# The context of an attention block loaded per batch, interleaved with x, in place of two halves

## The diff under test

The context is loaded in four pieces of 128 KB in place of two of 256 KB, each directly behind the x of its batch in the same queue. Each piece has its own semaphore, and each batch waits for its own piece.

```diff
-        ld_cx = [sem(f"ld_cx{h}") for h in range(HALVES)]
+        ld_cx = [sem(f"ld_cx{b}") for b in range(B)]
...
-            sp.dma_start(x[:, tok(0), :], x_in[:, tok(0), :]).then_inc(ld_x[0], 16)
-            sp.dma_start(x[:, tok(1), :], x_in[:, tok(1), :]).then_inc(ld_x[1], 16)
-            sp.dma_start(cx[:, 0:HT, :], ctx_in[:, 0:HT, :]).then_inc(ld_cx[0], 16)
+            for b in range(2):
+                sp.dma_start(x[:, tok(b), :], x_in[:, tok(b), :]).then_inc(ld_x[b], 16)
+                sp.dma_start(cx[:, tok(b), :], ctx_in[:, tok(b), :]).then_inc(ld_cx[b], 16)
             sp.dma_start(wa[:, :, :], wa_in).then_inc(ld_wa, 16)
             for b in (2, 3):
                 sp.dma_start(x[:, tok(b), :], x_in[:, tok(b), :]).then_inc(ld_x[b], 16)
-            sp.dma_start(cx[:, HT:TILES, :], ctx_in[:, HT:TILES, :]).then_inc(ld_cx[1], 16)
+                sp.dma_start(cx[:, tok(b), :], ctx_in[:, tok(b), :]).then_inc(ld_cx[b], 16)
...
-                if b % 2 == 0:
-                    dve.wait_ge(ld_cx[b // 2], 16)
+                dve.wait_ge(ld_cx[b], 16)
```

## The program it belongs to

```python
def aft_block(x, pos_encod):            # x: layernormed, pos_encod: the context
    emb = x + pos_encod
    q, k, v = emb @ wq + bq, emb @ wk + bk, emb @ wv + bv
    ek, ew = exp(k - max_k), exp(w - max_w)        # w: banded position bias
    y = sigmoid(q) * (ew @ (ek * v)) / (ew @ ek)
    a = layer_norm(y @ wo + bo + emb, gamma, beta)
    return layer_norm(relu(a @ w1 + b1) @ w2 + b2 + a, gamma, beta)

x = x + tanh(g_xattn) * aft_block(layernorm(x), ctx_1024)
x = x + tanh(g_ffn) * moe(layernorm(x))            # top 2 of 8 experts, SiLU-gated
```

## Where the time went without the edit

| | us |
|---|---|
| median of 3 runs | 129.2 |
| lowest and highest run | 129.14, 130.38 |
| profiled execution, its own time | 128.76 |
| span of the profiled execution | 127.0 |
| TensorE busy (share of the span) | 116.0 (91%) |
| VectorE busy | 101.2 (80%) |
| GpSimd busy | 77.9 (61%) |
| ScalarE busy | 73.8 (58%) |

### Its profile

The page is one execution under the profiler, slowest core; times in us unless marked ns, Lnnn a source line. Parts: engine busy times, 40 slices in busy tenths (PEclk is TensorE's granted clock), DMA queues, the critical chain, the costliest instruction groups (busy, mean ns, idle before and its releaser), DMA issues.

```text
span 127.0 us, 2031 instructions
## 1 busy us (share of the span) xinstructions
PE 116.0 (91%) x588; PEld 95.5 (75%) x588; DVE 101.2 (80%) x275; ACT 73.8 (58%) x152; POOL 77.9 (61%) x78
## 2 busy tenths in 40 slices
PE   6739899998999999999999999999979999999950
PEld 4438778976899699887888887888848888887740
DVE  0779759979949937898879897768999539879993
ACT  0416888857947897637497855717543633945320
POOL 0458029980059622393999997493949509699920
PEclk9976999999999999999999999999999999999999
DMA  4899302662000000000099100000000099100022
GB/s 108 257 350 379 130 0 45 207 150 100 0 0 0 0 5 0 0 0 3 18 288 319 49 0 0 0 0 0 0 0 5 18 292 295 64 3 5 0 83 83
DMA packets 5947, 10.34 MB, mean 81 GB/s; under 512 B 928, under 2 KB 1952, under 8 KB 5936
## 3 DMA queue, kind: packets, MB, share of 16 engines
q1 hardware_dynamic: 5072, 9.47, 23.7%
q10 hardware_dynamic: 864, 0.74, 1.9%
HBM read 9.65 MB, written 0.56 MB: 80 GB/s over the span
## 4 chain that ended last, share of the span: by engine, by line
PE 66%; DVE 13%; POOL 7%; issue 4%; DMA 4%; ACT 2%; POOLq 1%; SPq 1%; DVEq 0%; ACTq 0%
PE bank L765 14%; PE bank L767 13%; PE bank L766 13%; POOL hid_lo L342 7%; PE bank L840 6%; PE bank L854 6%; DMA cx<-ctx_in 4%; PE bank L776 4%; DVE y L449 3%; PE bank L852 2%; PE bank L808 2%; POOLq L146 1%; ACT n L637 1%; DVE pall L549 1%; DVE chosen L514 1%
## 5 line engine op out<-in xcount | busy, mean ns | idle before, releaser
L342 POOL TENSOR_TENSOR hid_lo<-hid,hid_hi 128x512 fp32r<-128x512 f32 x31 | 44.5, 1458 | 14.6 <-ACT hid_hi L626 13.2
L698 ACT ACTIVATE hid<-bank 128x512 f32<-128x512 f32 (+1 forms) x33 | 18.9, 579 | 15.3 <-PE bank L767 9.8
L532 DVE TENSOR_TENSOR hid<-hid,bank 128x512 f32<-128x512 f32 (+1 forms) x33 | 21.3, 666 | 8.0 <-PE bank L767 5.6
L765 PE MATMUL bank<-xfT_hi,ex_hi 128*128 128x512 f32 x64 | 25.7, 402 | 0.9 <-DVE hid L532 0.9
L626 ACT ACTIVATE hid_hi<-hid 128x512 fp32r<-128x512 f32 (+1 forms) x33 | 19.2, 613 | 11.2 <-DVE hid L532 9.7
L766 PE MATMUL bank<-xfT_lo,ex_hi 128*128 128x512 f32 x64 | 25.1, 392 | 0.0
L767 PE MATMUL bank<-xfT_hi,ex_lo 128*128 128x512 f32 x64 | 25.0, 391 | 0.0
L318 POOL TENSOR_TENSOR rstd<-ve,mhalf 128x2 f32<-128x2 f32 x16 | 11.2, 700 | 20.6 <-DVE ve L397 20.1
L325 POOL TENSOR_TENSOR ex_lo<-raw,ex_hi 128x512 fp32r<-128x512 f32 (+1 forms) x16 | 16.7, 1066 | 6.0 <-ACT ex_hi L626 6.0
L557 DVE TENSOR_TENSOR acc<-acc,pall 128x512 f32<-128x512 f32 (+1 forms) x17 | 16.6, 976 | 0.7
L765 PEld LDWEIGHTS bank<-xfT_hi,ex_hi 128*128 128x128 f32 x64 | 12.0, 188 | 4.5 <-DVE hid L532 1.6
(11 more groups left out here) (103 smaller groups left out, 199.1 us busy)
## 6 DMA issues: line engine op xcount, KB each, us to landing
pall<-p_dram SPq DMA_DIRECT2D x16, 256.0 KB, 6.2
raw<-experts_in SPq DMA_DIRECT2D x8, 384.0 KB, 5.1
x<-x_in SPq DMA_DIRECT2D x4, 128.0 KB, 4.0
cx<-ctx_in SPq DMA_DIRECT2D x2, 256.0 KB, 5.6
w<-w_in SPq DMA_DIRECT2D x2, 256.0 KB, 5.9
pos<-pos_in ACTq DMA_DIRECT2D x1, 256.0 KB, 5.5
wa<-wa_in SPq DMA_DIRECT2D x1, 256.0 KB, 5.8
out<-acc ACTq DMA_DIRECT2D x1, 256.0 KB, 2.0
```

The costliest lines, as they stand in the source:

```text
L342: pool.tensor_tensor(hid_lo[:, s, :], hid[:, s, :], f32(hid_hi[:, s, :]), ALU.subtract).then_inc(hidlo_done, 1)
L532: dve.tensor_tensor(hid[:, u % HID_SLOTS, cut], hid[:, u % HID_SLOTS, cut], bank[H2_BANK[u % 2]][:, cut], ALU.mult).then_inc(hid_done, 1)
L698: act.activation(hid[:, u % HID_SLOTS, cut], bank[H1_BANK[u % 2]][:, cut], ACT.Silu).then_inc(silu_done, 1)
L765: pe.matmul(dst, w_hi, m_hi, start=first, stop=False)
```

## On the chip

New time over old: 1.0088, so slower.

| | us |
|---|---|
| before, median of 8 executions (lowest, highest) | 129.28 (129.14, 130.45) |
| after, median of 8 executions (lowest, highest) | 130.59 (130.28, 131.13) |
| ratio after to before, 95% interval | 1.0088, 1.0052 to 1.0123 |
| profiled execution after, its own time and span | 130.58, 128.9 |

A forecast was written before the change was run, and what follows sets the result against it. The wait for the first context was taken to bound the kernel. Batch 1's transposes moving from 8.76 to about 8.6 us would gain about 0.2 us: 129.2 - 0.2 = 129.0 us, range 128.0 to 129.9 us.

The forecast's parts named there:

- what bounds the kernel: Before batch 1's transposes at 8.76 us: the wait for the first context, issued at 1.70 us and landing 5.32 us later.
- the order of VectorE: In VectorE's program, batch 1's statistics run ahead of batch 0's normalization, so a later x of batch 1 is waited for.
- the landing of x of batch 1: At the kernel's start: if bytes set the pace, this x lands half way, near 5.3 us, instead of by 4.02.
- the terms of the sum: After x lands: statistics 0.97, normalization 0.60, addition 0.42 us, ending at 7.3 us; then batch 1, transposes about 8.6 us.
- the case that x came early: x of batch 1 near 4.5 us: transposes about 1 us earlier, higher clock about 1 us more; 127.2 us, chance 0.20.
- slack of the later loads: Behind the first loads: later loads come after two more issues, which their slack was expected to hold; no size given.

## Afterwards

### Why the prediction was wrong

It forecast 129.0 us, a small gain, with a range of 128.0 to 129.9; the kernel took 130.59, slower by 0.9%.

**The main cause.** x of batch 1, now third in its queue, is awaited for 2.39 us by VectorE ahead of work on batch 0 that was ready from 4.91 us on, which starts TensorE late and, after a longer idle time, on the low clock. With only that x and batch 0's context exchanged back, and the four pieces kept, the kernel took 128.12 us, 2.5 us less than after the change (ratios to the kernel before 0.9897 and 1.0088).

**Right: what bounds the kernel, and that the order of VectorE matters.** The wait for the context ended as forecast, and the new wait is the one that the prediction named, statistics of batch 1 ahead of batch 0's normalization.

**Wrong in size: the landing of x of batch 1.** The step that failed said that bytes set the pace, so that x would land half way between 4.02 and 7.04 us, near 5.3. (Half way is 5.5, which would have left no gain at all.) It landed at 6.44. Half the bytes in the same place, issued at the same 1.70 us, saved 0.58 us and not 1.7, since a load there isn't served alone: with the loads that ScalarE's queue issues from 1.71 us on (position bias, norm rows and gate weights, 388 KB) held back until this x was there, it landed at 5.13 us. So in that one execution those loads were worth 1.3 us of its landing, which otherwise varied by 1.1 us between executions. The Trainium skill, DMA: Bandwidth & Descriptors, Queues, rings and completion order, says that each DMA engine takes turns between the queues it has work for; the drop from 6.44 to 5.13 us agrees. From 6.44 us on, the terms of the sum were nearly right: statistics, normalization and addition took 1.96 us to 8.42 (forecast 1.99), and batch 1's transposes came 1.3 us after that (forecast 1.3).

**Missed: the clock on the losing side.** The prediction counted the clock only for the case that x came early. In the kernel before, TensorE already ran on the low level for part of the first projections (0.56 and 0.59 from 8 to 12 us, 3.08 us for eight products). The late x lengthened its idle time before the transposes from 2.20 to 3.44 us, and the clock stood at 0.50 from 8 to 14 us: the same eight took 3.62 us, the four transposes behind them 1.03 instead of 0.60. In the two profiles the late start is 0.94 us and the stretch behind it, up to the later projections, another 0.92 us. That this is the clock the warm-ups show: with thirteen warm-up products instead of five in the kernel after, the transposes started at the same 9.70 us, the clock stayed at 1.00, that stretch was 1.56 us shorter and the time 129.12 us. With nine in both kernels, the old order took 128.74 us and the new one 129.08, 0.34 us apart instead of 1.31. The intervals of these ratios overlap, so the late start's own share is left between that 0.3 us and the 0.9 us of the two profiles; the clock makes up half to most of the loss. Idle for 3.44 us TensorE fell to clock 0.50; idle for 0.96 us, in the kernel with the loads exchanged back, it stayed at 1.00. The Trainium skill, TensorE: Matmul & The Clock Gate, Part 1, says that the clock gate goes by how busy TensorE has been of late; these two rows agree. The length of the idle time alone does not settle the pace: with ScalarE's loads held back TensorE idled only 1.37 us, and the eight products still took 3.62 us, at the pace of its warm-ups before (0.46 us for each instruction). How often the new order meets the low clock is known only from the eight executions, of which five had a mean granted clock of 0.966 to 0.968, against five of 25 of the kernel before at 0.967 to 0.969.

**Held: slack of the later loads.** Transfers have 4% of the chain of the kernel after, which is the one wait of 4.74 us for x, and a delay of 1.86 us at 16.32 us is still 1.79 us at the last sum. No cost of the two more issues shows; the kernel with the loads exchanged back has them too.

Open: how much of the 1% that the exchanged order gains over the kernel before comes from smaller pieces of the first two batches, how much from the interleaved order of the last two, and how much from the clock that was held, wasn't tried apart.

### What to carry to other kernels

When loads are reordered, write down for each consumer, in its program order, which load it asks for next; a load that comes early helps nobody if an in-order engine waits for another one first. Cut the transfer in pieces, but keep the order of first use, as the exchange shows. For a load that shares its time with another queue, don't scale its landing by its bytes alone, and where TensorE idles ahead of the late work, price its clock on both sides, since a delay of 0.94 us brought another 0.92 us.

### What the runs showed of the hardware that was not expected

- The landing of one and the same load varied between executions. x of batch 1 in third place, issued at 1.70 us, was taken up by VectorE at 6.46, 7.04 and 5.96 us in the profiles with five, nine and thirteen warm-ups; the 256 KB context of the old order at 7.04 and 7.82 us with five and nine. By these, one profile gives such a landing to no better than about 1 us.
- Four warm-up products more, which compute nothing that is used, took 0.6% off the kernel before (ratio 0.9943, 0.9908 to 0.9979).
- The row of the granted clock can read 1.00 while products run at the low pace. With ScalarE's loads held back eight product instructions took 3.62 us at a reading of 1.00, in the kernel after 3.62 us at 0.50. The durations of products tell which level it was.
- The same five warm-up products took 3.88 to 4.64 us in the four profiles that have five and start them all at 1.24 us, so the products become faster at a different moment in each execution.
